# Routed stages send rows ahead of a later root and treat both choices in one pass; softmax attentions place VectorE's work elsewhere in their slots

**Trace summary.** The page is one execution under the profiler, slowest core; times in us unless marked ns, Lnnn a source line. Parts: engine busy times, 40 slices in busy tenths (PEclk is TensorE's granted clock), DMA queues, the critical chain, the costliest instruction groups (busy, mean ns, idle before and its releaser), DMA issues. The chain is left out here.

```text
span 3773.1 us, 77117 instructions
## 1 busy us (share of the span) xinstructions
PE 3064.5 (81%) x29940; PEld 2354.6 (62%) x29994; DVE 2374.7 (63%) x8684; ACT 1762.1 (47%) x3303; POOL 667.6 (18%) x1005
## 2 busy tenths in 40 slices
PE   4788887747679459799889999999998799858883
PEld 2356664335467336466678888888887466536662
DVE  5755656864346653566577777777777555564547
ACT  1133331123235224344478888888886354312320
POOL 0000000051443340311022222222222000000001
PEclk9778987768878669899999999999999899956775
DMA  5000000003300015000000000000000000000000
GB/s 167 1 2 3 3 3 1 1 31 104 96 22 8 17 46 157 20 13 12 1 1 11 11 1 11 11 11 1 11 1 1 1 1 1 1 1 3 3 3 23
DMA packets 77611, 76.90 MB, mean 20 GB/s; under 512 B 8249, under 2 KB 65986, under 8 KB 77122
## 3 DMA queue, kind: packets, MB, share of 16 engines
q1 hardware_dynamic: 69058, 55.17, 4.9%
q0 software_dynamic: 8192, 16.79, 1.5%
HBM read 45.07 MB, written 26.87 MB: 19 GB/s over the span
## 5 line engine op out<-in xcount | busy, mean ns | idle before, releaser
L136 POOL TENSOR_SCALAR rstd<-mean_var 128x4 f32<-128x4 f32 x96 | 27.9, 291 | 1874.6 <-DVE mean_var L127 1874.6
L2110 DVE SCALAR_TENSOR_TENSOR shared_floats<-bank,L_b,shared_floats 128x512 f32<-128x512 f32 x208 | 155.6, 748 | 245.2 <-ACT shared_floats L2197 225.4
L165 PE MATMUL bank<-ident,xn 128*128 128x128 f32 x320 | 66.4, 344 | 291.5 <-DVE xn L153 205.8
L1641 PE MATMUL bank<-shared_floats 32*128 32x32 f32 (+4 forms) x2048 | 228.3, 351 | 77.0 <-DVE shared_floats L1786 46.6
L2197 ACT ACTIVATE shared_floats<-bank,L_b 128x512 f32<-128x512 f32 x208 | 142.9, 687 | 307.7 <-PE bank L2018 291.6
L2342 PE MATMUL bank<-layer,shared_floats 128*128 128x128 f32 x2048 | 273.9, 277 | 0.0
L2041 PEld LDWEIGHTS bank<-ffn,shared_floats 128*128 128x128 f32 x1664 | 220.4, 195 | 85.7 <-issue 71.7
L1786 DVE TENSOR_REDUCE shared_floats<-bank 128x2 f32<-128x256 f32 (+3 forms) x320 | 134.6, 471 | 198.8 <-PE bank L1655 198.4
L1641 PEld LDWEIGHTS bank<-shared_floats 32*128 32x128 f32 x2048 | 177.1, 221 | 125.4 <-DVE shared_floats L1786 64.4
L2634 ACT ACTIVATE shared_floats<-bank,layer 128x256 f32<-128x256 f32 x512 | 209.4, 472 | 92.2 <-PE bank L2329 92.2
L2342 PEld LDWEIGHTS bank<-layer,shared_floats 128*128 128x128 f32 x2048 | 252.2, 194 | 0.0
(11 more groups left out here) (299 smaller groups left out, 8300.3 us busy)
## 6 DMA issues: line engine op xcount, KB each, us to landing
shared_floats<-bins SPq DMA_DIRECT2D x32, 320.0 KB, 4.3
results<-shared_floats SPq DMA_DIRECT2D x32, 320.0 KB, 3.6
expert_weights<-in_dram_experts SPq DMA_DIRECT2D x32, 312.0 KB, 3.2
layer<-in_dram_layers SPq DMA_DIRECT2D x8, 902.0 KB, 4.5
bins<-zero SPq DMA_DIRECT2D x1, 5760.0 KB, 22.6
ffn<-in_ffn SPq DMA_DIRECT2D x1, 2496.0 KB
bins<-xn,f_bin_row POOLq DMA_INDIRECT x128
results<-results,result_rows POOLq DMA_INDIRECT x128
```

Source lines behind the costliest of these rows:

```text
L1641: T.matmul(k.bank[4 + r % 2][:, at_a:at_a + wide_a], q_heads[rows32(r), blk * P:(blk + 1) * P], kk[rows32(r), half_a * BK + begin_a:half_a ...
L2110: V.scalar_tensor_tensor(out=act[:, :], in0=k.bank[3 + g % 2 * 2][:, :], scalar=b13[:, 2 * r + 1:2 * r + 2], in1=act[:, :], op0=ALU.add, o ...
```

**Old kernel.**

| what | value |
|---|---|
| median of 3 runs | 3760.41 us (3758.84 to 3772.58) |
| the profiled execution | 3774.49 us, span 3773.1 us |
| TensorE (PE) busy in the span | 3064.5 us, 81% |
| VectorE (DVE) busy | 2374.7 us, 63% |
| ScalarE (ACT) busy | 1762.1 us, 47% |
| GpSimd (POOL) busy | 667.6 us, 18% |
| mean granted TensorE clock | 0.864 |
| the causal attention in the trace | about 175 to 575 us |
| the two routed loops in the trace | up to about 880 us, and about 1250 to 1400 us |
| the blocked attention in the trace | about 3340 to 3680 us |

**Reference program.**

```python
def _L1_ffn_ref(x, ...):                       # N = 4096 rows, K = 2, E = 16
    C = int(np.ceil(CAP_FACTOR * NK / E))      # 640
    probs = softmax(x_tokens @ router_w + router_b)
    vals, idx = top_k(probs, K)
    vals = vals / (sum(vals) + 1e-09)
    oh_e = one_hot(idx_flat, E)
    pos = (cumsum(oh_e, axis=0) * oh_e).sum(axis=1) - 1
    within = (pos < C)
    pos_c = clip(pos, 0, C - 1)
    expert_inputs = zeros((E, C, d)).at[idx_flat, pos_c].add(x_pair * within)
    expert_outputs = vmap(_mlp)(expert_inputs, w_gate, w_up, w_down)
    gathered = expert_outputs[idx_flat, pos_c] * (vals_flat * within)
    return x + _mlp(x, sw_gate, sw_up, sw_down) + gathered.sum over the two choices

# attention of layers 0 and 3, 16 heads of 8 features
att = softmax(mask(rope(q) @ rope(k).T * scale));  out = (att @ v) @ w_out.T
```

**Modification.**

- `router_pick` writes both choices' one-hot rows into one buffer `hots` with one comparison, and their sum into a buffer `hot` of its own, so the second choice's row needn't be subtracted out again.
- `choose_rows` multiplies and reduces both choices in one pass, over 128 columns in place of twice 64.
- GpSimd's loop in the routed stage issues the eight transfers of chunk i ahead of the root of chunk i + 3, instead of behind it.
- In the softmax stages the maxima go to one of two buffers, so that `parts` (VectorE's splitting of the maxima) can run one step later in the causal stage, and after the second slot in the blocked one; the other jobs (`stats`, `apply`, `heads`, `add`, `project`) are listed at other places.

```diff
 def router_pick(k, p, E, ranked, slot=0):
...
-    for nth in range(2):
-        of = indexf[:, :].rearrange("p (t k) -> p t k", k=8)[:, :, nth:nth + 1].broadcast_to([P, TPC, E])
-        k.v.count(V.tensor_tensor(by_expert(hot[nth][:, :], E),
-                                  k.expert_ids[:, 0:E].unsqueeze(1).broadcast_to([P, TPC, E]), of, ALU.is_equal))
+    of = indexf[:, :].rearrange("p (t k) -> p k t", k=8)[:, 0:2, :]
+    k.v.count(V.tensor_tensor(hots.rearrange("p (k t e) -> p k t e", k=2, e=E),
+                              k.expert_ids[:, 0:E].unsqueeze(1).unsqueeze(1).broadcast_to([P, 2, TPC, E]),
+                              of.unsqueeze(3).broadcast_to([P, 2, TPC, E]), ALU.is_equal))
     V.wait_ge(k.v.sem, k.v.n)
-    k.v.count(V.tensor_tensor(hot[0][:, :], hot[0][:, :], hot[1][:, :], ALU.add))
+    k.v.count(V.tensor_tensor(b["hot"][:, :], hots[:, 0:TPC * E], hots[:, TPC * E:2 * TPC * E], ALU.add))
...
 def choose_rows(k, s, i):
...
-    v.count(V.tensor_tensor(b["hot0"][:, :], b["hot0"][:, :], b["hot1"][:, :], ALU.subtract))
-    V.wait_ge(v.sem, v.n)
-    for nth, hot in enumerate((b["hot0"], b["hot1"])):
-        for values, to in ((probs, weight), (counts, place)):
-            v.count(V.tensor_tensor(product[:, :], hot[:, :], values[:, :], ALU.mult))
-            V.wait_ge(v.sem, v.n)
-            v.count(V.tensor_reduce(to[:, nth * TPC:(nth + 1) * TPC], by_expert(product[:, :], E1), AX.X, ALU.add))
-            V.wait_ge(v.sem, v.n)
+    both = lambda ap: tiles(ap, TPC * E1)
+    for values, to in ((probs[:, :], weight), (counts[:, :], place[:, :])):
+        v.count(V.tensor_tensor(both(product[:, :]), both(b["hots"][:, :]),
+                                values.unsqueeze(1).broadcast_to([P, 2, TPC * E1]), ALU.mult))
+        V.wait_ge(v.sem, v.n)
+        v.count(V.tensor_reduce(to, by_expert(product[:, :], E1), AX.X, ALU.add))
+        V.wait_ge(v.sem, v.n)
...
 def ffn1_gpsimd(k, s):
...
     for i in range(NC):
         n = s.c0 + i
-        if i + 3 < NC:
-            ln_rstd(k, s, i + 3)
         bin_row, xn = k.sb(f"f1_bin_row{n % XN_RING}", [P, K1], U32), k.xn(s.t0 + i)
         G.wait_ge(k.sem("f1_rows"), n + 1)
         for at in range(K1):
             G.indirect_dma_start(k.bins[:, :], bass.IndirectOffsetOnAxis(bin_row[:, at:at + 1], 0),
                                  xn[:, tile(at % TPC)], None).then_inc(k.sem(f"f1_sent{n % XN_RING}"), 16)
+        if i + 3 < NC:
+            ln_rstd(k, s, i + 3)
...
     def maxima(n, p):
-        rd, tops = a.rounds_a[rd], k.sb("at_tops", [P, 4 * BLOCKS])
+        rd, tops = a.rounds_a[rd], k.sb(f"at_tops{n % 2}", [P, 4 * BLOCKS])
...
-CAUSAL_ORDER = [("stats", 0, 0), ("score", 0, 0), ("values", 0, 0), ("copy values", 0, 0),
-                ("score", 1, 0), ("weigh", 1, 2), ("shifts", 0, 1), ("copy shifts", 0, 1), ("project", 0, 0), ("heads", 0, 0),
-                ("score", 2, 0), ("values", 1, 0), ("copy values", 1, 0),
-                ("score", 3, 0), ("weigh", 2, 2), ("divide", 0, 2), ("project", 1, 0), ("heads", 1, 0), ("apply", 0, 0),
-                ("score", 4, 0), ("out", 0, 2), ("add", 0, 2), ("values", 2, 0), ("copy values", 2, 0), ("turn", 0, 0),
+CAUSAL_ORDER = [("score", 0, 0), ("parts", 0, 1), ("values", 0, 0), ("copy values", 0, 0),
+                ("score", 1, 0), ("stats", 0, 0), ("weigh", 1, 2), ("shifts", 0, 1), ("copy shifts", 0, 1), ("project", 0, 0),
+                ("heads", 0, 0),
+                ("score", 2, 0), ("apply", 0, 0), ("values", 1, 0), ("copy values", 1, 0),
+                ("score", 3, 0), ("weigh", 2, 2), ("divide", 0, 2), ("project", 1, 0),
+                ("score", 4, 0), ("heads", 1, 0), ("out", 0, 2), ("values", 2, 0), ("copy values", 2, 0), ("turn", 0, 0),
                 ("copy turned", 0, 0), ("q heads", 0, 0), ("k heads", 0, 0),
-                ("score", 5, 0), ("weigh", 0, 1), ("values", 3, 0), ("copy values", 3, 0), ("parts", 0, 0)]
+                ("score", 5, 0), ("add", 0, 2), ("weigh", 0, 1), ("values", 3, 0), ("copy values", 3, 0)]
...
-BLOCKED_ORDER = [("stats", 0, 0), ("score", 0, 0), ("weigh", 0, 3), ("divide", 0, 3), ("values", 0, 0), ("copy values", 0, 0),
-                 ("score", 1, 0), ("shifts", 0, 1), ("copy shifts", 0, 1), ("project", 0, 0), ("heads", 0, 0),
-                 ("values", 1, 0), ("copy values", 1, 0), ("out", 0, 3), ("add", 0, 3), ("project", 1, 0), ("heads", 1, 0),
-                 ("apply", 0, 0), ("values", 2, 0), ("copy values", 2, 0), ("turn", 0, 0), ("copy turned", 0, 0),
-                 ("q heads", 0, 0), ("k heads", 0, 0), ("values", 3, 0), ("copy values", 3, 0), ("parts", 0, 0)]
+BLOCKED_ORDER = [("score", 0, 0), ("project", 0, 0), ("heads", 0, 0), ("weigh", 0, 3), ("divide", 0, 3), ("stats", 0, 0),
+                 ("values", 0, 0), ("copy values", 0, 0),
+                 ("score", 1, 0), ("shifts", 0, 1), ("copy shifts", 0, 1), ("project", 1, 0), ("heads", 1, 0),
+                 ("values", 1, 0), ("copy values", 1, 0), ("out", 0, 3), ("apply", 0, 0), ("add", 0, 3), ("parts", 0, 0),
+                 ("values", 2, 0), ("copy values", 2, 0), ("turn", 0, 0), ("copy turned", 0, 0),
+                 ("q heads", 0, 0), ("k heads", 0, 0), ("values", 3, 0), ("copy values", 3, 0)]
```

More of the change, by code:

```diff
@@ L184, in router_buffers @@
 def router_buffers(k, p, E, slot=0):
-    names = {"logits": "logits", "probs": f"probs{slot}", "choice": "choice", "hot0": "hot0", "hot1": "hot1"}
-    return {n: k.sb(f"{p}_{name}", [P, TPC * E]) for n, name in names.items()}
+    names = {"logits": "logits", "probs": f"probs{slot}", "choice": "choice", "hot": "hot"}
+    buffers = {n: k.sb(f"{p}_{name}", [P, TPC * E]) for n, name in names.items()}
+    buffers["hots"] = k.sb(f"{p}_hots", [P, 2 * TPC * E])
+    return buffers
 def router_logits(k, p, E, w, xnT, bank=1):
@@ L253, in router_pick @@
     V, b = k.nc.vector, router_buffers(k, p, E, slot)
-    hot, top = (b["hot0"], b["hot1"]), k.sb("top", [P, TPC * 8])
+    hots, top = b["hots"][:, :], k.sb("top", [P, TPC * 8])
     index, indexf = k.sb("index", [P, TPC * 8], U32), k.sb("indexf", [P, TPC * 8])
@@ L274, in normalised_weights @@
     probs, row_sum = b["probs"], k.sb("row_sum", [P, TPC])
-    k.v.count(V.tensor_tensor(probs[:, :], probs[:, :], b["hot0"][:, :], ALU.mult))
+    k.v.count(V.tensor_tensor(probs[:, :], probs[:, :], b["hot"][:, :], ALU.mult))
     V.wait_ge(k.v.sem, k.v.n)
@@ L792, in route @@
         router_choose(k, "f1", E1, n)
-        V.tensor_copy(chosen_bf[:, :], b["hot0"][:, :]).then_inc(k.sem("f1_chosen"), 1)
+        V.tensor_copy(chosen_bf[:, :], b["hot"][:, :]).then_inc(k.sem("f1_chosen"), 1)
         normalised_weights(k, "f1", E1, 1e-9, "f1_weights")
@@ L843, in choose_rows @@
     weight, result_row = routed(k, i)
-    counts, probs, product = k.sb("f1_counts", [P, TPC * E1]), b["probs"], b["logits"]
+    counts, probs, product = k.sb("f1_counts", [P, TPC * E1]), b["probs"], k.sb("f1_product", [P, 2 * TPC * E1])
     place, within, spare = (k.sb(f"f1_{x}", [P, K1]) for x in ("place", "within", "spare"))
@@ L1791, in parts @@
     def parts(n):
-        tops, parts = k.sb("at_tops", [P, 4 * BLOCKS]), k.sb("at_parts", [P, BLOCKS * P], BF16)
+        tops, parts = k.sb(f"at_tops{n % 2}", [P, 4 * BLOCKS]), k.sb("at_parts", [P, BLOCKS * P], BF16)
         high, rest = k.sb("at_high", [P, 4 * BLOCKS], BF16), k.sb("at_rest", [P, 4 * BLOCKS])
@@ L2099, in weights @@
         n = s.c0 + i
-        v.count(V.tensor_tensor(b["probs"][:, :], b["probs"][:, :], b["hot0"][:, :], ALU.mult))
+        v.count(V.tensor_tensor(b["probs"][:, :], b["probs"][:, :], b["hot"][:, :], ALU.mult))
         V.wait_ge(v.sem, v.n)
```

**Forecast.** The prediction took the routed loops to be bound by a cycle between VectorE and GpSimd, and TensorE to wait in the softmax stages. Gains of 62 + 14 + 10 = 86 us gave 3674 us, range 3636 to 3712.

**Effect.** The kernel now needs 2.5% less time.

The kernel took 3673.46 us (median of 8 runs, 3667.96 to 3677.69) against 3767.15 us before (8 runs): a ratio of 0.9753, 95% interval 0.9742 to 0.9765, some 94 us less. The profiled execution's span fell from 3773.1 to 3678.1 us, by 95.0 us.

The account below looks back on a forecast made before the run.

Parts of the forecast that it names:

- The cycle of sends and normalisation: Routed loops: late GpSimd sends and VectorE's normalisation wait on each other; sends first removes 2 x 27.8 = 55.6 us.
- One pass over both choices: Routed loops: six VectorE operations fewer per chunk, five wider; 0.9 us kept over 16 chunks gives 14 us.
- The deduction for new waits: Routed stages: 8 us taken off the gain for new waits on TensorE and GpSimd's nearly full step.
- The causal attention: Causal softmax stage: new lists free perhaps a quarter of TensorE's 55 us of waits for maxima, 14 us.
- The blocked attention: Blocked softmax stage: earlier projections free about half of TensorE's 21 us of waits for rotated heads, 10 us.
- The routed loops: Routed stages together: 55.6 us from sends first and 14 us from one pass, less 8 us, give 62 us.

**Why the prediction was right in its sum, and where it was not.**

**The cycle of sends and normalisation: right, and the main cause.** The prediction read that GpSimd's root of a later chunk held back sends whose row numbers had been ready for 15.7 us, and that VectorE then waited for these sends, ten times 5.5 us. With GpSimd's order changed alone, the kernel took 3730.39 us against 3765.37 us (ratio 0.9912, interval 0.9874 to 0.9949), each routed loop fell from 125 to 107 us, and the wait was gone. It is the largest single part, 35 of 94 us. The sends also fitted the step as forecast: GpSimd now stands idle for 3.4 us ahead of the first send of five of the eight chunks.

**One pass over both choices: right in size, 14 us forecast, and right that it counts because VectorE then sets the step.** With the sends first, the pass took another 11.5 us off the two loops; alone it took 4.3 us, as the wait for sent rows grew from 27.8 to 32.8 us in the first loop.

**The deduction for new waits: the term that was mis-sized.** The prediction took 8 us off for new waits on TensorE and for a nearly full step of GpSimd. VectorE's idle time ahead of the line that adds TensorE's counts and ahead of the shared output was 9.4 us in the two loops before and 28.1 us after: 18.7 us more, over twice the term. Thus the loops gave 48 us, not 62; the 4.9 us between them aren't clear of the spread. With six of eight sends of each chunk left out (so that most rows don't reach their experts), the loops took 84.8 and 86.4 us in place of 100.5 and 101.5, and 0.8 of the 28.1 us were left: leaving these sends out saved 15.7 + 15.1, about 31 us, so it is sends in flight that cost the waits, by a way that stays open. GpSimd's step was not the cause, as it still had idle time, and an earlier down product of TensorE took only 5.3 and 6.6 us off the loops, with the gap ahead of the counts still at 8.1 us in the first.

The Trainium skill, page "SBUF — State Buffer", section "Who interferes with whom", says that a VectorE operation with two SBUF inputs contends with a GpSimd instruction that reads SBUF, and that TensorE and ScalarE never wait on anyone there. In this case's traces VectorE's busy time in the first loop fell only from 78.9 to 77.1 us with six of eight sends left out, and ScalarE's Silu, which reads what TensorE made, came 2.3 us behind TensorE's record with sends in flight and 0.4 us without: VectorE's port alone can't be the whole of it here.

**The causal attention: right in direction, too small.** Forecast was a quarter of 55 us of TensorE's waits for maxima, 14 us; the stage fell by 23.3 us in the two profiles, and by 19 us between the means of three profiles with the old and three with the new list. The 55 us were scaled up from a part of the stage, and the whole stage held 45.7; they fell by 10.7 us, about the quarter that was forecast. What the sum had no term for is busy time of TensorE: between the means of three it fell from 340 to 332 us, 8 of the 19 us, at granted clocks of 0.85 to 0.87 and then 0.87 to 0.89. Busy time times clock is 292 us within 1% in all six profiles, so by this estimate that part goes with the clock; why the clock differed wasn't tried. The later splitting of maxima (with its second buffer) and the later statistics alone brought the stage to 396.7 us, about two thirds of the gain.

**The blocked attention: the change named was right, the mechanism was not.** The prediction had half of TensorE's 21 us of waits for rotated heads go, 10 us, because the projections come earlier. It had read one of two lines of these waits; the stage held 29.6 us in both. The earlier projections alone did bring the stage from a mean of 323.5 to 306.5 us, nearly all of its 19 us. But the waits for the heads went only from 29.6 to 25.7 us. Some 9 us are TensorE's busy time (a mean of 266.6 to 257.8 us), the rest idle time in small pieces; what makes the difference isn't settled.

So the forecast of 3674 us met 3673.46 us by luck. The routed loops gave some 14 us less than forecast, the attentions 15 us more in these profiles, and 8 us came from elsewhere, without a term. And the forecast was 86 us off 3760.41 us, the median of three runs; the median of eight was 3767.15 us, and the kernel gained 94 us.

**What to carry to other kernels.**

An engine that issues transfers can set the step of a loop: look at what stands ahead of the transfer in its program, and how long its operands had been ready. A wait that ends a cycle hides other work in the loop, so a shorter computation is worth little until the wait is gone (4.3 us alone, 11.5 us behind the reordering). And once transfers run beside matmuls that they didn't run beside before, leave most of them out in an experiment to see what their company costs.

**What the runs showed of the hardware that was not expected.**

While GpSimd's indirect sends were in flight, what waited for TensorE's counting and widening started late by TensorE's records. In the first routed loop of the changed kernel VectorE stood idle for 1.0 to 1.5 us ahead of the counts in every step, and the load of ScalarE's Silu table started 1.5 to 2.6 us behind the recorded end of the widening; with six of eight sends of each chunk left out it was no idle time and 0.1 to 0.4 us. In one step the counts were added 3.73 us behind the recorded end of the counting (771.34 to 775.07), against 1.86 us with no send in flight (765.04 to 766.90), where VectorE had no idle time at all. Not every signal was late: while sends were in flight, the copy of the transposed chunk on ScalarE started at 767.72 us, 0.1 us behind TensorE's transposition.

One send landed about 2.3 us behind its start: the eighth of a chunk was issued at 802.71 us in the kernel before, and the normalisation that waited for it started at 804.98. The Trainium skill, page "DMA: Bandwidth & Descriptors", section "Anatomy of one DMA — SWDGE (gpsimd) path", puts a transfer issued by GpSimd at about 2.0 us and its bytes at 436 GB/s, for 128 rows of 512 bytes an estimate of 2.15 us; this case's trace agrees with its 2.27 us.
